# Routing-weight products moved from GpSimd to VectorE, and VectorE's order in a feed-forward chunk changed

**Profiler page.** The page is one execution under the profiler, slowest core; times in us unless marked ns, Lnnn a source line. Parts: engine busy times, 40 slices in busy tenths (PEclk is TensorE's granted clock), DMA queues, the critical chain, the costliest instruction groups (busy, mean ns, idle before and its releaser), DMA issues. The chain is left out here.

```text
span 616.2 us, 9625 instructions
## 1 busy us (share of the span) xinstructions
PE 522.9 (85%) x3287; PEld 384.8 (62%) x3287; DVE 417.8 (68%) x1239; ACT 259.1 (42%) x451; POOL 218.9 (36%) x239
## 2 busy tenths in 40 slices
PE   4878698998999998899989869789898986768893
PEld 2668596875555654555548758678648934355693
DVE  5697739438786797687636796967548545784581
ACT  4664142314665664566764334532303207320130
POOL 2070624430322232123234352737431631327154
PEclk9889999998999999899999998979999999765997
DMA  6040646623425215132343313213021120111200
GB/s 201 29 134 4 199 136 170 190 77 125 134 79 173 86 63 162 37 97 87 130 161 148 121 36 105 69 54 117 26 66 42 41 85 1 34 41 49 78 28 30
DMA packets 42207, 56.16 MB, mean 91 GB/s; under 512 B 5842, under 2 KB 22768, under 8 KB 41904
## 3 DMA queue, kind: packets, MB, share of 16 engines
q1 hardware_dynamic: 40112, 51.73, 26.8%
q0 software_dynamic: 2048, 3.83, 1.9%
HBM read 40.77 MB, written 15.07 MB: 91 GB/s over the span
## 5 line engine op out<-in xcount | busy, mean ns | idle before, releaser
L906 DVE TENSOR_REDUCE tile_max<-ps 128x4 f32<-128x512 f32 x160 | 101.3, 683 | 27.1 <-PE ps L1274 14.1
L634 ACT ACTIVATE sil<-ps 128x512 f32<-128x512 f32 x72 | 43.0, 598 | 107.8 <-PE ps L1161 107.7
L1159 PE MATMUL ps<-xh,wuh 128*128 128x512 f32 x144 | 65.6, 455 | 15.6 <-DVE pair L893 10.0
L651 ACT ACTIVATE arena_f<-ps 128x512 f32<-128x512 f32 x112 | 61.6, 599 | 30.0 <-PE ps L1290 29.6
L1274 PE MATMUL ps<-arena_r,qrow 128*128 128x512 f32 x160 | 66.7, 429 | 4.2 <-DVE tile_max L906 3.2
L1290 PE MATMUL ps<-arena_r,krow 128*128 128x512 f32 x160 | 69.4, 446 | 1.0 <-issue 0.7
L519 POOL TENSOR_TENSOR xs<-veps,mhalf 128x4 f32<-128x4 f32 x24 | 24.9, 1040 | 121.1 <-DVE veps L797 121.1
L1421 PE MATMUL ps<-maskb,identb 128*128 128x512 bf16 x247 | 61.0, 408 | 6.9 <-ACT mgb L609 5.5
L1161 PE MATMUL ps<-xl,wuh 128*128 128x512 f32 x144 | 59.8, 416 | 0.0
L1160 PE MATMUL ps<-xh,wul 128*128 128x512 f32 x144 | 59.8, 415 | 0.0
L542 POOL TENSOR_SCALAR_AFFINE_SELECT arena_f<-arena_f 128x512 f32<-128x512 f32 x32 | 20.3, 634 | 100.8 <-ACT arena_f L651 100.8
(11 more groups left out here) (203 smaller groups left out, 1185.9 us busy)
## 6 DMA issues: line engine op xcount, KB each, us to landing
xf<-cw_rows SPq DMA_DIRECT2D x44, 256.0 KB, 3.7
cwb_own<-cw_rows SPq DMA_DIRECT2D x20, 256.0 KB, 3.9
arena_f<-in_w SPq DMA_DIRECT2D x2, 2048.0 KB, 10.0
qrow<-q_rows SPq DMA_DIRECT2D x16, 192.0 KB
arena_r<-k_rows SPq DMA_DIRECT2D x64, 48.0 KB
krow<-k_rows SPq DMA_DIRECT2D x16, 192.0 KB
arena_r<-q_rows SPq DMA_DIRECT2D x64, 48.0 KB
disp<-empty SPq DMA_DIRECT2D x2, 1056.0 KB, 8.4
```

The lines of the kernel that those rows point to most:

```text
L634: sc.activation(sil[:, n % 2, :], GU[n % 2][:, 0, :], ACT.Silu).then_inc(silu_done, 1)
L651: sc.activation(pt[k][:, :, P * (t - k):P * (t - k) + P], src, ACT.Exp, scale=DH ** -0.5).then_inc(exp_done, 1)
L906: v.tensor_reduce(tile_max[g % 2][:, t, k, :], src, X, ALU.max).then_inc(max_done, 1)
L1159: pe.matmul(dst, ah, bh, start=start, stop=False)
```

**Timings so far.**

- Time, median of 3: 619.07 us (615.04 to 620.02)
- Profiled execution: 617.93 us, span 616.2 us
- TensorE matmul busy: 522.9 us (85%)
- VectorE busy: 417.8 us (68%)
- ScalarE busy: 259.1 us (42%)
- GpSimd busy: 218.9 us (36%)
- Mean granted TensorE clock: 0.94
- One weigh on GpSimd (28 that write the tile act): median 1.29 us
- 0 to 155 us: TensorE's waits for products in the tile pair: 10.0 us in 4 waits
- 360 to 380 us: TensorE busy, VectorE busy, clock: 14.2 us, 14.4 us, 0.83
- 380 to 400 us: the same: 16.8 us, 18.8 us, 1.00
- 400 to 420 us: the same: 17.2 us, 13.5 us, 0.83
- Up-projection matmul at 371.22 us / at 375.67 us: 0.63 us / 0.40 us

**Reference program.**

```python
x = x + 0.5 * L0_ffn(layernorm(x))    # first gated feed-forward ("f0")
x = x + L0_attn(layernorm(x))         # 16 heads of 8, causal ("at")
x = x + 0.5 * L0_ffn(layernorm(x))    # second gated feed-forward ("f1")
x = x + 0.5 * L1_ffn(layernorm(x))    # 8 experts, top 1, capacity 256 ("m0")
x = x + L1_attn(layernorm(x))         # gated linear recurrence ("rg")
x = x + 0.5 * L1_ffn(layernorm(x))    # "m1"
```

```python
scores = sigmoid(x @ gate_w.T)
# two of four groups, then four of the experts left; cw is 0 for the others
cw = 2.5 * topk_w / (topk_w.sum(-1) + 1e-20)
hg = einsum('nh,eih->nei', x, Wg); hu = einsum('nh,eih->nei', x, Wu)
act = silu(hg) * hu
y = einsum('nei,ne,ehi->nh', act, cw, Wd)
y = y + silu(x @ Ws_g.T) * (x @ Ws_u.T) @ Ws_d.T
```

**Patch.** The product with the routing weights is issued by VectorE in place of GpSimd, at the same step. VectorE's order within a step of a feed-forward becomes: low parts (T, Q, K), the product of the chunk, the weigh of an earlier chunk, then the other steps beside the chunk. ScalarE's exponential of the expert router comes behind the silu of its step in place of ahead of it. In the second feed-forward the expert router's steps from R1 on come one step later, and so do T, R and the routing steps of batches 2 and 3 in part.

```diff
-        L1_LATER = [(-4, "S"), (-3, "A"), (2, "T"), (4, "R"), (5, "r0"), (5, "r1"), (6, "r2"), (6, "r3"), (7, "r4"),
+        L1_LATER = [(-4, "S"), (-3, "A"), (3, "T"), (5, "R"), (5, "r0"), (6, "r1"), (6, "r2"), (7, "r3"), (7, "r4"),
                     (8, "W")]
...
-            front("f1", NK * b + 12, ST_M0, b, [(0, "S"), (1, "A"), (3, "T"), (4, "R1"), (5, "m1"), (6, "C"), (6, "m2"), (7, "m3")])
+            front("f1", NK * b + 12, ST_M0, b, [(0, "S"), (1, "A"), (3, "T"), (5, "R1"), (6, "m1"), (7, "C"), (7, "m2"), (8, "m3")])
...
-        KEYS = [("pre", 11), ("f0", NF + 2), ("at", len(STEPS)), ("f1", NF + 2), ("m0", 8), ("rg", len(RG_ORDER)),
+        KEYS = [("pre", 11), ("f0", NF + 2), ("at", len(STEPS)), ("f1", NF + 3), ("m0", 8), ("rg", len(RG_ORDER)),
...
         # GpSimd
-            def weigh(s, i):
-                if i % NK == 0:
-                    return
-                m = weighed(s, i)
-                pool.wait_ge(mul_done, NF * s + i + 1)
-                pool.wait_ge(cw_in[m % CW_BUFS], 16 * (m // CW_BUFS + 1))
-                a = slot_of(s, i)
-                pool.tensor_tensor(a, a, cwb[m % CW_BUFS], ALU.mult).then_inc(cw_done, 1)
...
-                    if key in ("f0", "f1"):
-                        for n in weighs_at(int(key[1]), i):
-                            weigh(int(key[1]), n)
...
         # ScalarE
+            def choice_exp(st, n):
+                bl = router_tiles(st, n)
+                w = bl.stop - bl.start
+                sc.wait_ge(lg_sub, router_step(st, n) + 1)
+                sc.activation(ex[:, 0:w, :], lg[:, 0:w, :], ACT.Exp).then_inc(lg_exp, 1)
...
-                    if name == "m1":
-                        bl = router_tiles(st, n)
-                        w = bl.stop - bl.start
-                        sc.wait_ge(lg_sub, router_step(st, n) + 1)
-                        sc.activation(ex[:, 0:w, :], lg[:, 0:w, :], ACT.Exp).then_inc(lg_exp, 1)
+                    if name == "m1" and key != "f1":
+                        choice_exp(st, n)
...
                         if i < NF:
                             silu(int(key[1]), i)
+                        for name, st, n in beside(key, i):
+                            if name == "m1":
+                                choice_exp(st, n)
...
         # VectorE
+            def weigh(s, i):
+                if i % NK == 0:
+                    return
+                m = weighed(s, i)
+                v.wait_ge(mul_done, NF * s + i + 1)
+                v.wait_ge(cw_in[m % CW_BUFS], 16 * (m // CW_BUFS + 1))
+                a = slot_of(s, i)
+                v.tensor_tensor(a, a, cwb[m % CW_BUFS], ALU.mult).then_inc(cw_done, 1)
...
-            def besides(key, i):
+            def besides(key, i, urgent=None):
                 for name, st, n in beside(key, i):
                     op = (name, st, n)
+                    if urgent is not None and urgent != (name in ("T", "Q", "K")):
+                        continue
...
-                    besides(key, i)
+                    if key in ("f0", "f1"):
+                        besides(key, i, True)
+                        if i < NF and (key == "f1" or i >= 4):
+                            mul(int(key[1]), i)
+                        for n in weighs_at(int(key[1]), i):
+                            weigh(int(key[1]), n)
+                        besides(key, i, False)
+                    else:
+                        besides(key, i)
...
                     if key in ("f0", "f1"):
-                        if i < NF and (key == "f1" or i >= 4):
-                            mul(int(key[1]), i)
                         for n in downs_at(int(key[1]), i):
```

**Effect.** New time over old: 1.0454, so slower.

| | Median | Ratio to before, 95% interval |
|---|---|---|
| before | 619.55 us (615.04 to 622.42) | |
| after | 649.37 us (644.53 to 649.6) | 1.0454 [1.0412, 1.0496] |

The change made the kernel slower by 4.5%, about 30 us. The forecast was 607 us. The row of before has one execution more than the median of 619.07 us above.

What follows compares the result with a forecast made beforehand. It took TensorE, in fixed chunk order and closest to full but stopping for VectorE, as the limit in the feed-forwards. Sum: 619 - 7 - 4 - 3 + 2 = 607 us, range 597 to 617.

Steps and rivals of the forecast that it cites:

- new waits of a fuller VectorE cost about 2 us: Both feed-forwards: VectorE, fuller with the weighs, makes new waits costing about 2 us; the down-projection should seldom wait.
- The gain from the low part: Second feed-forward: 7 of TensorE's 9.9 us of stops for the router's low part go, with 4 us of slow clock.
- The price of the weigh: VectorE: a weigh costs 0.69 us, like another product of two SBUF tiles; 32 are 22 us in the second feed-forward.
- the relief: VectorE, second feed-forward: without GpSimd's weighs, normalisations give back 9 us and steps like the tiny one 5 to 8 us.
- The strongest way to the other side: VectorE gets no relief, 64 weighs cost 44 us, it sets some chunks: near 628 us; slower by over 1% had 0.08.
- The first feed-forward: 0 to 155 us: 3 of the 10 us of waits for products were to go.
- a down projection two chunks behind its weigh: Feed-forwards: a weigh comes one chunk later but takes half as long, so the down-projection should seldom wait.
- attention and the stages behind: Outside the two feed-forwards: these stages were to keep their lengths.

**Why the prediction was wrong.**

The prediction was 607 us, for a kernel that went from 619.55 to 649.37 us.

**The main cause.** VectorE's new order in a chunk (low parts, product, then small steps) made the kernel slower. TensorE executes a fixed program. One step after VectorE writes the routing weights (two steps in the first of the three turns, one for each batch routed there) it transposes them, and one step after the one-hot choice it counts the choices, and both stand ahead of the next up projection. With the small steps first, VectorE did those of a step while TensorE and ScalarE were still at that step's chunk (in the third turn before, the weights were written by 405.13 us and the product of that step, which waited for its silu, started at 408.97 us). With the product first, it can't begin them before the silu of the chunk is there; it waits, and then has them all in a row with the products. Ahead of the three stops for the routing weights its last wait for a silu ended 11.3, 11.9 and 15.5 us before the weights were written, and in between it did nothing but work, while TensorE came to the transpose and stood there 4.2, 6.8 and 4.5 us. In the second feed-forward TensorE's stops at the transpose and at the count were 15.6 and 6.3 us. With this order alone in the kernel before, and nothing else changed but the ScalarE step that it needs, the kernel took 649.39 us, 1.0457 of before; the whole change is 1.0454. That the two are so equal is in part chance: with the order alone the second feed-forward grew by 26.0 us and the first not at all (135.5 against 136.1 us). Moving the weighs as well, on top of the new order, shortened the second by some 8 us (159.4 to 151.7 us) and lengthened the first by 6 us (135.7 to 141.7 us). With the old order put back into the changed kernel it took 623.58 us. With VectorE's order as changed and only TensorE's two reading points one step later it took 624.80 us.

**How the stops make 18.5 us in that stage.** From the last maximum of attention to the last silu the stage grew from 133.2 to 151.7 us. All of TensorE's waits in that stretch add up to 18.3 us before and 30.5 us after, 12.2 us more. Its busy time grew from 114.8 to 121.2 us, 6.4 us more, while the granted clock fell from 0.95 to 0.89: an up-projection matmul is 0.63 us long behind a stop for the routing weights and 0.39 us at full clock, and the mean of the last of each three went from 408 to 432 ns. Together 18.6 us. The Trainium skill, page "Perfetto Trace Analysis", section "Matmul Optimizations", says that the matmul engine scales its power with utilization and that matmuls should run back to back; this trace agrees, each of the three stops for the routing weights (4.2, 6.8 and 4.5 us) being followed by up-projection matmuls of 0.63 us, half clock.

**The step of the prediction that failed** is the term "new waits of a fuller VectorE cost about 2 us". It looked for new waits in VectorE's load and never followed the new order to TensorE's readers of what the small steps write. The trace of before had the distance in it: the routing weights had 0.1 us to spare in the first turn, 4.4 us in the second and 4.1 us in the third (written at 404.91 us, transposed at 409.22 us), and the new order puts them behind a product that has to wait for its own chunk. The spare time was used up and TensorE's stops at the two points came to 21.9 us; to them come 11.8 us of waits for weighs in the first feed-forward, below. The term was 2 us.

**The gain from the low part (7 us, and 4 us of slow clock) did not arrive.** TensorE's stops of 9.9 us for the low part of the transposed input did vanish, more than the 7 us of the forecast. But the routing steps came later too, as the other half of that shift, and that eats the distance to the transpose. With the weigh on VectorE and the old order, the later step lists had TensorE waiting 8.6 us for routing weights and none for the low part (ratio 1.0045), the old lists 8.2 us for the low part and none for routing weights (ratio 0.9977); these two kernels differ also in the place of one exponential on ScalarE. With the new order and the old lists it was 7.4 and 6.4 us, and the time that of the whole change, 649.15 us. A wait was turned into another.

**The price of the weigh was right, and the relief larger than forecast.** A weigh took 684 ns (0.69 us was forecast). VectorE's operations did get faster once GpSimd stopped weighing: the normalisation from 784 to 356 ns, an operation of the expert router on 32 elements from 1048 to 187 ns. 64 weighs of 684 ns are 43.8 us, VectorE's busy time grew by 2.8 us, so 41 us came back. In the second feed-forward its busy time was 89.4 us of 151.7 us, less than the 91.8 us of before; the forecast had it grow by 7 us there, with 14 to 17 us of relief for 22 us of weighs, and about 23 us came back. The Trainium skill, page "SBUF — State Buffer", section "Who interferes with whom", says that a `tensor_scalar` can take the port pair that VectorE and GpSimd share, and that an instruction with two SBUF inputs contends with a GpSimd instruction that reads SBUF; the trace agrees, with the normalisation (a `tensor_scalar`) for the one and the router's operation, both of whose inputs lie in SBUF, for the other.

**The strongest way to the other side had the right sign and the wrong reason.** It had no relief for VectorE and VectorE saturated, at 628 us. The relief came, and the loss was larger. VectorE waited 44.0 us for silus in that stage after the change and 22.8 us before: over the stage it was not full, though it was in the stretches ahead of the stops. It waited for TensorE, and then TensorE for it. With the weighs back on GpSimd and the new order kept, the kernel was still at 646.47 us.

**The first feed-forward** was to gain 3 us and lost 5.6 us. The waits of 10.0 us for products in the tile pair went, but TensorE's down projections now waited 11.8 us for weighs (8.7 and 3.1 us), and none before. The prediction had a down projection two chunks behind its weigh, so that it should seldom wait. That is so in the second feed-forward; in steps 10 to 12 of the first, a weigh and the down projection that reads it stand in the same step. With the move of the weigh as the only change these waits were 9.6 us and the stage grew by 2.2 us; with the new order as the only change it did not grow (135.5 against 136.1 us). So the move of the weigh causes most of them (with the new order and the weighs on GpSimd TensorE waited 5.7 us for weighs there): GpSimd could weigh an old chunk while VectorE did small steps or waited for the next silu, and on VectorE the weigh stands behind both (ahead of the longest of these waits, 3.6 us, VectorE did small steps from 40.08 to 44.08 us, then a product, then the weigh). The same move shortened the second feed-forward by 5.1 us; attention and the end took 1.7 and 1.3 us more, and the whole came out even, 618.22 us (ratio 0.9977 [0.9953, 1.0001]). These are stages of one execution each.

**What stays open.** The prediction had attention and the stages behind at their old lengths. Attention took 3.2 us more and the stages behind the last silu 4.2 us more. Behind the last silu TensorE's waits for the one-hot choice rose from 6.6 to 8.6 us (one of them, 1.92 us, is among the 6.3 us above) and those for the normalised input from 9.7 to 11.2 us. Each of the six variants has both stages longer than before, attention by 1.7 to 3.7 us and the end by 1.3 to 5.6 us; why, no run isolates.

**What to carry to other kernels.**

When the order of an in-order engine changes, go through everything that the postponed steps write, find who reads it in the other engines' fixed programs, and compare the spare time of each in the old trace (end of the write to start of the read) with the delay; a read that shows no wait may have only a few microseconds to spare, or, as in the first turn here, 0.1 us. To put a step behind an operation that waits for another engine is more than its own length: it ties the step to that engine's progress, and where that engine reads the step's result, it stops itself. To move a chain of steps later, so that one wait ends, shortens the way to the chain's own reader and buys one wait with another, unless the reader moves too. Here even that did no more than undo the damage: with the reading points moved the kernel took 1.0076 of the time before, and no variant was faster than before beyond its interval.

**What the hardware showed that was not expected.**

GpSimd's weighs cost VectorE nearly as much as doing them itself: 82 us left GpSimd, 43.8 us came to VectorE, and VectorE was only 2.8 us busier. Even an operation on 4 elements per partition (a `tensor_scalar` of the expert router, mean 1047 ns before, 173 ns after) took 0.87 us longer beside the weighs, of which one takes 1.29 us. It is not every operation that is held. In the kernel before:

```profile
374.99 1.29 POOL L534 TENSOR_TENSOR act<-act,cwb_own 128x512 f32<-128x512 f32 x1 [5.09 <-DVE act L893]
375.04 0.19 DVE L1007 TENSOR_TENSOR lg<-ps,t 128x32 f32<-128x32 f32 x1
375.27 1.04 DVE L1011 SCALAR_TENSOR_TENSOR wt<-lg,cst 128x32 f32<-128x32 f32 x1
```

The weigh runs on GpSimd from 374.99 to 376.28 us. The first operation on VectorE, with one input in PSUM, takes its usual 0.19 us in the middle of it. The second, with both inputs in SBUF, takes 1.04 us and ends at 376.31 us, with the weigh.
